# Two-layer gated cross-attention with experts: layer two's key product moved one place later on TensorE, its copy one place later on VectorE

### What is the reference?

```python
def reference(x, ctx, mask0, mask1, g_xattn, g_ffn, ...):
    # x (4, 512, 128), ctx (4, 32, 128), 16 heads of 8
    x = x + tanh(g_xattn[0]) * L0_xattn(layernorm(x), ctx, ctx, mask0, ...)   # softmax(q k / sqrt(8)) v, then Wo
    x = x + tanh(g_ffn[0]) * L0_ffn(layernorm(x), ...)       # 8 experts, each takes its 256 best of 2048 tokens; silu
    x = x + tanh(g_xattn[1]) * L1_xattn(ctx, layernorm(x), mask1, ...)        # keys and values from ctx @ W_kv
    x = x + tanh(g_ffn[1]) * L1_ffn(layernorm(x), ...)       # 2 shared and 16 routed experts, top 4; gelu
    return x
```

### What does the change do?

On TensorE the key product of layer two, `K:1:0`, stands behind the value products of the first batch, `PV:0:0`, instead of ahead of them. On VectorE its copy stands behind the last maximum of the second batch, `SM:1:1`, instead of ahead of it. Everything else is kept.

```diff
 ORDER = {
     "tensor": """
...
-        V:0:0 Q:0:2 NT:0:0 S:0:0 SH:0:0 WR:1:0 SM:0:1 SM:3:1 LN:0:3 SU:0:0 SM:2:1 SM:1:1 K:1:0 PV:0:0 OX:0:0
+        V:0:0 Q:0:2 NT:0:0 S:0:0 SH:0:0 WR:1:0 SM:0:1 SM:3:1 LN:0:3 SU:0:0 SM:2:1 SM:1:1 PV:0:0 K:1:0 OX:0:0
         O:0:0 NT:0:1 S:0:1 SH:0:1 LN:0:4 Q:0:3 LN:1:0 SU:0:1 SM:0:2 UP0:0:0 PR:0:0 SM:3:2 SM:2:2 PR:2:0 SM:1:2
...
     "vector": """
...
-        LS:0:3 NT:0:0 V:0:0 WR:1:0 SM:0:1 SM:3:1 LS:0:4 SM:2:1 M1:0:0 K:1:0 SM:1:1 NM:0:1 WG:0:0 LS:1:0 R0:0:0
+        LS:0:3 NT:0:0 V:0:0 WR:1:0 SM:0:1 SM:3:1 LS:0:4 SM:2:1 M1:0:0 SM:1:1 K:1:0 NM:0:1 WG:0:0 LS:1:0 R0:0:0
         RM:0:0 M0:0:2 XT:0:4 RP:0:0 PG:0:0 SM:0:2 SM:3:2 CM:0:0 SM:2:2 SM:1:2 NM:0:2 WG:0:1 LS:1:1 R0:0:1 M0:0:3
```

### What does the profiler show before the change?

The page is one execution under the profiler, slowest core; times in us unless marked ns, Lnnn a source line. Parts: engine busy times, 40 slices in busy tenths (PEclk is TensorE's granted clock), DMA queues, the critical chain, the costliest instruction groups (busy, mean ns, idle before and its releaser), DMA issues.

```text
span 102.7 us, 1935 instructions; the slowest of 8 cores (99.9 to 102.7 us)
## 1 busy us (share of the span) xinstructions
PE 92.0 (90%) x618; PEld 61.5 (60%) x624; DVE 71.6 (70%) x252; ACT 63.4 (62%) x140; POOL 26.8 (26%) x56
## 2 busy tenths in 40 slices
PE   5979999948986999999999999999996999788991
PEld 2244574423542649325847488877795887378990
DVE  5288797949688596699984637868789641887531
ACT  4146339470397659976989797863488429595400
POOL 7349979808672004000000720420000000000000
PEclk9999999999999999999999999999999999999999
DMA  2899999999930000000000000000000000000001
GB/s 65 162 277 239 286 273 308 353 361 261 280 141 2 0 0 6 3 0 0 0 0 0 0 0 10 0 0 0 0 0 0 6 0 0 0 0 0 6 0 51
DMA packets 3433, 7.94 MB, mean 77 GB/s; under 512 B 544, under 2 KB 1472, under 8 KB 3296
## 3 DMA queue, kind: packets, MB, share of 16 engines
q1 hardware_dynamic: 3424, 7.82, 26.4%
HBM read 7.69 MB, written 0.13 MB: 76 GB/s over the span
## 4 chain that ended last, share of the span: by engine, by line
PE 55%; DMA 12%; ACT 9%; SPq 9%; DVE 8%; issue 5%; DVEq 0%; ACTq 0%
DMA W<-in_w 12%; PE bank L1021 10%; PE bank L1004 5%; PE bank L1093 4%; ACT L567 4%; PE bank L885 4%; PE bank L810 3%; PE bank L920 3%; PE bank L1066 2%; SPq L434 2%; SPq L438 2%; PE bank L896 2%; PE bank L909 2%; PE bank L814 2%; PE bank L946 2%
## 5 line engine op out<-in xcount | busy, mean ns | idle before, releaser
L1218 DVE TENSOR_REDUCE mx<-bank 128x16 f32<-128x512 f32 x18 | 12.0, 687 | 4.5 <-PE bank L814 3.4
L567 ACT ACT_TABLE_LOAD x9 | 11.5, 1283 | 0.2
L1021 PE MATMUL bank<-wdn,MID 128*128 128x256 f32 (+1 forms) x48 | 11.5, 382 | 0.1
L1021 PEld LDWEIGHTS bank<-wdn,MID 128*128 128x128 f32 (+1 forms) x48 | 8.8, 190 | 2.2 <-issue 0.8
L496 POOL TENSOR_SCALAR XN<-X,less_mean,rstd 128x128 f32<-128x128 f32 x18 | 8.9, 508 | 1.9 <-ACT rstd L580 1.7
L383 POOL TENSOR_SCALAR PX<-P 128x512 f32<-128x512 f32 x4 | 2.6, 658 | 24.9 <-DVE P L1286 22.9
L613 ACT ACTIVATE PT<-bank 128x512 f32<-128x512 f32 x16 | 8.3, 597 | 0.1
L1038 PE MATMUL bank<-idle 128*128 128x512 bf16 x21 | 7.1, 489 | 1.1 <-POOL idle L499 1.1
L810 PE MATMUL bank<-KR,QR 128*128 128x512 f32 x16 | 7.7, 511 | 0.1
L635 ACT ACTIVATE MID<-bank,bup 128x256 f32<-128x256 f32 (+1 forms) x12 | 5.2, 470 | 3.8 <-PE bank L1004 3.7
L1195 DVE BATCH_NORM_STATS2 stats<-bank 128x6 f32<-128x128 f32 x20 | 4.9, 290 | 3.6 <-PE bank L920 3.4
(11 more groups left out here) (193 smaller groups left out, 207.7 us busy)
## 6 DMA issues: line engine op xcount, KB each, us to landing
XBT<-in_x_t SPq DMA_DIRECT2D x4, 256.0 KB, 10.3
wdn<-in_w_down SPq DMA_DIRECT2D x1, 1024.0 KB, 15.3
W<-in_w SPq DMA_DIRECT2D x1, 848.0 KB, 12.0
X<-in_x SPq DMA_DIRECT2D x3, 256.0 KB, 7.5
wup<-in_w_up SPq DMA_DIRECT2D x1, 682.0 KB, 9.0
wdn<-in_w_dn SPq DMA_DIRECT2D x1, 576.0 KB, 16.8
wup<-in_w_up SPq DMA_DIRECT2D x1, 576.0 KB, 17.7
wdn<-in_w_tail SPq DMA_DIRECT2D x1, 384.0 KB, 16.3
```

The source lines that it names most:

```text
L567: act.preload_act_table_set(name)
L1021: ins = pe.matmul(bank[k][:, 2 * D * (g % 2):2 * D * (g % 2) + 2 * D], MID[0:rows_in, NF * g + f, 128 * j:128 * j + 128], wdn[0:rows_in, f ...
L1218: dve.tensor_reduce(mx[:, at, :], bank[k][:].rearrange("p (h k) -> p h k", h=H), AX_X, ALU.max)\
```

### How fast was the old version?

| | |
|---|---|
| median of 3 executions | 104.94 us (104.06 to 106.07) |
| the profiled execution's own time | 104.49 us |
| span of the slowest core (core 4) in it | 102.7 us |
| spans of all cores | 99.9 to 102.7 us |
| TensorE matmuls busy | 92.0 us (90%) |
| VectorE busy | 71.6 us (70%) |
| ScalarE busy | 63.4 us (62%) |
| GpSimd busy | 26.8 us (26%) |
| granted clock, every core | 1.000 |

### Did it help?

New time over old: 0.9892, so faster.

The changed kernel takes 103.40 us (median of 4, 103.11 to 103.63); the kernel before, with one more execution beside them, 104.72 us (104.06 to 106.07). The ratio is 0.9892, with a 95% interval of 0.9851 to 0.9933: 1.1 us faster, between 0.7 and 1.6. The profiled execution took 103.63 us, and its slowest core, now core 1, spans 101.8 us.

What follows compares the result with a forecast made beforehand. It took the chain from W's late last piece through VectorE to TensorE's projection as the limit: projection 0.65 us earlier, less some loss at table loads, 0.5 to 0.65 us gained. Forecast 104.4 us, between 103.4 and 105.3.

Steps and rivals of the forecast that it cites:

- The direction and the path: Landing of W's last piece through key copy, maximum, halving, AT and projection to TensorE's transposes at 31.67: projection 0.65 us earlier.
- The term that was mis-sized: VectorE's halving before AT: follows the key copy at 23.5 instead of 24.15 and keeps its 0.99 us beside GpSimd.
- The value products in the hole: TensorE idle 1.36 us from 21.2, awaiting W's last piece: the value products (1.07 us) fill it, 21.2 to 22.3.
- No loss later on: Behind 32 us TensorE is nearly full: the earlier start carries to the end, less some table-load loss, leaving 0.5 to 0.65 us.
- Worth most on the core whose piece lands last: That core is slowest at 102.7 us, the next stands at 101.7, so nearly all of the gain can show.
- The strongest way to the other side: Where the piece is early, raw tiles wait for the key copy (0.35 us and hand-over); if that core sets the end, 105.3 us.

### Why was the prediction right, but for the size of one term?

**Main cause.** VectorE took the copy of layer two's keys, which waits for a late transfer, ahead of a maximum whose data were ready. Behind that copy stood the maximum (0.68 us), the halving (a 128x64 operation that splits the maxima into two bf16 halves) and AT (the weighing of the value products), and behind AT the projection on TensorE. Moving the maximum ahead of the copy cut the way from the key product's start to the projection's start from 3.31 to 2.18 us on the slowest cores of the two traces. VectorE's half of the change alone measured a ratio of 0.9911 (0.9866 to 0.9956), TensorE's half alone 1.0049 (0.9998 to 1.0101), both together 0.9892 (0.9851 to 0.9933) and, in a second comparison, 0.9882 (0.9806 to 0.9958).

**The direction and the path: right.** The prediction followed the landing of the last piece of W through the key copy, maximum, halving and AT to the projection and on to the transposes at 31.67 us. Each of these started earlier, the transposes by 0.97 us (31.67 to 30.70). It forecast 104.4 us from 104.94, a gain of 0.5 us; the kernels measured 103.40 and 104.72, and by the ratio the gain is 1.1 us, twice the forecast. 103.40 lies on the lower end of the stated range (103.4 to 105.3), so the path was right and the size was not.

**The term that was mis-sized.** The forecast kept the halving at 0.99 us, "since GpSimd is still at work there", and so came to 0.65 us at the projection. From the key product's start, which is the landing on both slowest cores, it was 1.13. The halving was 0.99 us long only because it had to wait for the GpSimd instruction that was running (it ended at 25.14, that instruction at 25.05). That instruction, the spread of the keys, can't start until 0.43 us after the start of the key copy; with the maximum gone from between copy and halving, the halving starts at 0.27 us and is ahead of it. On the slowest core after, it still met another GpSimd instruction (the raw tiles) and took 0.65; on five cores it took 0.22. Copy to halving shrank by 0.79 us where 0.65 was forecast, since the forecast let the halving wait for the copy's whole length while it starts 0.27 us behind the copy's start, as the maximum did before. Halving to AT shrank by 0.33 where nothing was forecast. With GpSimd's two long instructions (raw tiles and spread of the keys) moved behind its short normalised rows in the kernel before, and VectorE's and TensorE's order kept, the halving took 0.23 to 0.44 us and the ratio was 0.9957 (0.9914 to 1.0000): the cause of the stretch is shown, its worth in the time only roughly.

**The value products in the hole.** The forecast opened with TensorE's idle 1.36 us. Filling it is not what gained: with the value products moved ahead of the key product and VectorE's order kept, VectorE idled for the key product, which now came after the value products even where its data was early, and then did maximum and halving in the old order; the projection started at 25.3 us in the mean over the cores instead of 24.5. Behind VectorE's half it does serve the late cores: key product to projection was 2.45 us on the core whose piece landed last with VectorE's half alone, and is 2.0 to 2.2 with both. In the times the difference (0.9911 against 0.9892) is smaller than the intervals.

**No loss later on: right, and less than allowed for.** The forecast took off up to 0.15 us for the table loads of ScalarE. The stretch from the row sums at 32 us to the end took 70.7 us before and after, to the tenth. In seven traces, and in the second one of the kernel after (76.8), the slowest core's span ended 76.8 to 77.1 us behind its projection's start, whatever had been moved.

| kernel | projection starts, slowest core | its span |
|---|---|---|
| before | 25.88 | 102.7 |
| TensorE's half | 25.55 | 102.6 |
| VectorE's half | 24.78 | 101.6 |
| both | 24.91 | 101.8 |
| columns early, old order | 25.11 | 102.0 |
| columns early, new order | 24.70 | 101.7 |
| GpSimd moved, old order | 26.01 | 103.0 |

This holds for the cores where the conversion of the 32x512 mask on VectorE, behind the projection, takes 1.20 or 1.21 us: 50 of the 64 cores of the eight traces, the slowest of each among them. On the 14 others it takes 0.42 to 0.57, and on 13 of these the span ends 75.9 to 76.3 us behind the projection's start (76.8 on one). So the slowest core is not only one that is late at the projection, but also one with the long conversion, and the difference, about 0.8 us between the means of the two groups, is an estimate of what that costs. No run took it away.

**"Worth most on the core whose piece lands last": right in part.** In the two profiled executions the median core's span was 101.25 us before and after, and only the slowest fell, from 102.7 to 101.8; the projection started at 24.46 us in the mean over the cores before and at 24.41 after, on the slowest at 25.88 and 24.91. But these are single executions. With VectorE's half alone the median core gained as well (101.70 to 101.16 us, the slowest 102.83 to 101.84, as means over 21 executions of the kernel before and 9 with the half). In the second comparison of the whole change the median core gained too (102.33 to 101.33 us) and the slowest more (103.64 to 102.17), as means over 12 executions of the kernel before and 3 of the kernel after. With the key product's 128 columns of W sent early and the old order kept, the kernel reached 0.9909 (0.9868 to 0.9951), about as much as the change. That fits a gain that was mostly the hiding of a late transfer, but the early transfer also lowered the median core (101.70 to 100.87 us, as means over 21 and 9 executions), so it isn't proof. With the columns early, the new order was another 0.4% ahead, which the intervals don't separate from zero.

**The strongest way to the other side: real, but hidden on the slowest core.** The prediction named the raw tiles' wait for the key copy, which the value products used to cover. It came, 0.53 to 0.54 us on every core. On the slowest core it cost nothing beyond what the projection had waited for AT anyway (0.70 us before, none after). Where the piece was early and the halving met nothing it did cost: counted from the first of the two products (key or value) to the projection, such a core took 2.55 us before (core 5), and the four cores after that waited neither for the piece nor for GpSimd took 3.02 to 3.05. It didn't show because such cores had room, 99.9 us of span on core 5 against 102.7 on the slowest.

### What carries over to other kernels?

An in-order engine that takes a result with a late input ahead of one that is ready makes all behind it late; look for the copy with an idle time in front of it, and ask which ready instruction behind it could go first. Judge such a move by the engine whose chain leads to the next stage: here it was VectorE, while the more visible hole, on TensorE, was worth nothing by itself. And before a long duration is carried over into a forecast, ask whether it is work or a wait: the same instruction at 0.23 and at 0.99 us on two cores of one trace is waiting, and a reordering can end that wait as well.

### What was unexpected of the hardware?

- A small VectorE operation with both inputs in SBUF took 0.22 to 1.01 us over the eight traces, by what GpSimd was doing as it started. On every core where it took 0.3 us or more it ended 0.08 to 0.09 us behind the end of the GpSimd instruction that was running (25.14 and 25.05; 24.17 and 24.09).
- A recorded start isn't yet the moment that decides. On core 5 of the kernel after, GpSimd's raw tiles started at 22.71 and the halving at 22.80, and yet the halving took 0.22 and the raw tiles 0.78 instead of 0.69. On the slowest core, where the halving came 0.12 us behind, it was the halving that waited.
- The same holds for the conversion of a mask, from one tile in SBUF to another. That of layer two's mask took 0.28 to 0.29 us on every core before, and 0.73 and 0.76 on the two cores where, with the columns of W sent early, it started beside GpSimd's raw tiles (22.04, after 21.94). The larger one (32x512) comes 7 to 8 us later. On the slowest cores before and after alike it takes 1.20 us, starting 0.12 us after GpSimd's next spread of the keys (KR); the change left that as it was. VectorE, then GpSimd, slowest core of the kernel after:

```profile
28.72 1.20 DVE L1210 TENSOR_SCALAR shift<-TAB 32x512 bf16<-32x512 int32 x1
...
28.60 1.05 POOL L410 TENSOR_TENSOR KR<-W,kcol 128x512 fp32r<-128x512 f32 x1
```

  On core 5 of the kernel before it started 0.57 us ahead of that instruction and took 0.44. On core 7 of the kernel after, in the second comparison, it took 0.49, and there GpSimd's instruction, which started 0.18 us behind it, took 1.21 instead of 1.05: it is the later of the two that waits. That this conversion is waiting was read from the traces alone; no run took it away.
- One and the same transfer let the key product start, where it was waited for, anywhere from 21.5 to 23.7 us over the cores and executions of these traces. A kernel that ends with its slowest core can pay for the last of these, though the core at 23.68 was not the slowest of its trace, and a profile of one execution shows only one draw.
